# GpSimd instead of VectorE scales, shifts, rectifies and masks the even rows in the scan stretch

### What is the reference?

```python
out = jnp.concatenate([x[row], edge_attr], axis=1)
h = out @ W1a + b1a
h = jax.nn.relu(_bn(h, g1a, be1a))                 # _bn: over all edges
out = h @ W2a + b2a
out = jax.ops.segment_sum(out, col, num_segments=x.shape[0])   # col is sorted
out = jnp.concatenate([x, out], axis=1)
return _mlp(out, W1b, b1b, g1b, be1b, W2b, b2b)
```

### What was edited?

The three VectorE instructions on a group of even rows are gone from the loop, whose turns are now all alike. GpSimd works on the same tile with four instructions ahead of each group's adding gathers: a product with the broadcast scale, a sum with the broadcast shift, a maximum with zero, and a product with the mask column. Each waits for the one before, and the gathers wait for the fourth and, as before, for the stored chunks.

```diff
@@ -1462,9 +1462,23 @@
                     nc.gpsimd.indirect_dma_start(even_rows_n[:, i, :], None, even_table,
                                                  bass.IndirectOffsetOnAxis(ap=ends_i[:, i:i + 1], axis=0)
                                                  ).then_inc(s_even, 16)
+                def along(k):
+                    return scale_row[:, k, :].unsqueeze(1).broadcast_to([P, G, P])
+
+                pool.wait_ge(s_rowc, 1)
+                pool.wait_ge(s_even, 16 * NC)
                 for g in range(NG):
+                    here = slice(g * G, (g + 1) * G)
+                    z_part = even_rows_n[:, here, :]
+                    nc.gpsimd.tensor_tensor(z_part, z_part, along(0), ALU.mult).then_inc(s_evens, 1)
+                    pool.wait_ge(s_evens, 4 * g + 1)
+                    nc.gpsimd.tensor_tensor(z_part, z_part, along(1), ALU.add).then_inc(s_evens, 1)
+                    pool.wait_ge(s_evens, 4 * g + 2)
+                    nc.gpsimd.tensor_scalar(z_part, z_part, 0.0, None, ALU.max).then_inc(s_evens, 1)
+                    pool.wait_ge(s_evens, 4 * g + 3)
+                    nc.gpsimd.tensor_tensor(z_part, z_part, wide(take_z[:, here], G, P), ALU.mult).then_inc(s_evens, 1)
                     stored = nc.gpsimd.value_load(need_i[:, g:g + 1], min_val=3, max_val=C + 2)
-                    pool.wait_ge(s_evens, g + 1)
+                    pool.wait_ge(s_evens, 4 * g + 4)
                     pool.wait_ge(s_uc, stored)
                     sum_gathers(g)
 
@@ -1598,42 +1612,16 @@
                                                  run_sum[1 - k % 2][:, CE // 2 - 1:CE // 2],
                                                  ALU.mult, ALU.add).then_inc(s_sn, 1)
 
-                def along(k):
-                    return scale_row[:, k, :].unsqueeze(1).broadcast_to([P, G, P])
-
-                def normed(t, k):
-
-                    first = TURNS - NG
-                    here = bass.ds(t * G - first * G, G)
-                    z_part = even_rows_n[:, here, :]
-                    if k == 0:
-                        dve.wait_ge(s_even, 16 * NC)
-                        V(nc.vector.tensor_tensor(z_part, z_part, along(0), ALU.mult))
-                    elif k == 1:
-                        V(nc.vector.tensor_tensor(z_part, z_part, along(1), ALU.add))
-                    else:
-                        nc.vector.scalar_tensor_tensor(z_part, z_part, 0.0, wide(take_z[:, here], G, P),
-                                                       ALU.max, ALU.mult).then_inc(s_evens, 1)
-
-                def turn(t, ks, more=False):
-                    if more:
-                        dve_steps.enter(t, 2)
+                def turn(t, ks):
                     for k in ks:
                         if left(t, k) >= 1:
                             added(*following(t, k))
                         scanned(t, k)
-                        if more and k < 3:
-                            normed(t, k)
 
                 added(0, 0)
                 turn(0, range(4))
-                with dve.Fori(1, TURNS - NG) as t:
+                with dve.Fori(1, TURNS) as t:
                     turn(t, range(4))
-                dve_steps.base += dve_steps.k - (TURNS - NG) * 2
-                dve_steps.k = 0
-                with dve.Fori(TURNS - NG, TURNS) as t:
-                    turn(t, range(4), more=True)
-                dve_steps.leave(TURNS)
                 turn(TURNS, range(LEFT))
 
                 for g in range(NG):
```

### What did one profiled run look like?

The page is one execution under the profiler, slowest core; times in us unless marked ns, Lnnn a source line. Parts: engine busy times, 40 slices in busy tenths (PEclk is TensorE's granted clock), DMA queues, the critical chain, the costliest instruction groups (busy, mean ns, idle before and its releaser), DMA issues. The chain is left out here.

```text
span 4687.6 us, 51223 instructions
## 1 busy us (share of the span) xinstructions
PE 2832.4 (60%) x13018; PEld 1817.8 (39%) x13018; DVE 2255.9 (48%) x6973; ACT 1647.8 (35%) x3259; POOL 3349.3 (71%) x3445
## 2 busy tenths in 40 slices
PE   4444344444434444412888888888888888876668
PEld 3444333344433333411444333333333333333336
DVE  6666666666666666654212222221122222268996
ACT  4223333322233332222433333333333333346664
POOL 3777777777777777766777777777777777766553
PEclk7666666666666666655998988888888888865556
DMA  3222222222222122234555454444445444479994
GB/s 84 62 54 54 54 54 50 54 54 54 54 54 54 50 54 54 54 53 116 145 147 151 138 134 131 130 128 128 134 134 134 134 129 129 126 264 406 363 370 151
DMA packets 444678, 565.54 MB, mean 121 GB/s; under 512 B 308877, under 2 KB 325832, under 8 KB 419181
## 3 DMA queue, kind: packets, MB, share of 16 engines
q1 hardware_dynamic: 323548, 445.21, 29.3%
q0 software_dynamic: 120800, 120.01, 12.7%
q10 hardware_dynamic: 304, 0.03, 0.0%
HBM read 289.85 MB, written 275.14 MB: 121 GB/s over the span
## 5 line engine op out<-in xcount | busy, mean ns | idle before, releaser
L277 POOL DMA_INDIRECT work<-node_table,idx x1568 | 1485.9, 948 | 538.4 <-issue 465.0
L277 POOL DMA_INDIRECT big<-h_table,idx x1568 | 1479.5, 944 | 494.8 <-issue 474.9
L710 PE MATMUL banks<-tgt_n,big 128*128 128x98 f32 x3136 | 620.1, 389 | 899.2 <-ACT big L575 899.2
L1304 DVE BATCH_NORM_STATS2 work<-banks 128x512 f32 (+1 forms) x392 | 273.7, 699 | 1431.2 <-PE banks L1142 1431.2
L710 PEld LDWEIGHTS banks<-tgt_n,big 128*128 128x128 f32 x3136 | 603.7, 300 | 916.2 <-ACT big L575 916.2
L1234 ACT COPY big<-banks 128x512 f32<-128x512 f32 x392 | 403.4, 1029 | 900.4 <-PE banks L1146 898.6
L1142 PE MATMUL banks<-big,w1a 128*128 128x512 f32 x784 | 503.9, 730 | 39.6 <-ACT big L1229 37.3
L581 ACT ACTIVATE expo<-expd 128x32 f32<-128x32 f32 x98 | 22.5, 229 | 1366.0 <-DVE expd L647 1366.0
L659 DVE SCALAR_TENSOR_TENSOR work<-work,expo 128x65 f32<-128x65 f32 x1568 | 453.6, 289 | 74.9 <-ACT work L586 1.7
L1145 PE MATMUL banks<-big,w1a 128*128 128x512 f32 x784 | 458.5, 670 | 0.0
L1133 PE MATMUL banks<-ident,big 128*128 128x128 f32 x1568 | 274.6, 333 | 288.4 <-DMA big<-h_table,idx 287.6
(11 more groups left out here) (248 smaller groups left out, 3060.1 us busy)
## 6 DMA issues: line engine op xcount, KB each, us to landing
z_rows_d<-big SPq DMA_DIRECT2D x98, 1024.0 KB, 4.1
big<-z_rows_d SPq DMA_DIRECT2D x98, 1024.0 KB
att_sums<-work SPq DMA_DIRECT2D x98, 528.0 KB
even_table<-work SPq DMA_DIRECT2D x98, 512.0 KB
z_rows_d<-work SPq DMA_DIRECT2D x98, 512.0 KB, 7.1
big<-in_edge_attr_dram SPq DMA_DIRECT2D x97, 512.0 KB
work<-node_table,idx POOLq DMA_INDIRECT x1568
big<-h_table,idx POOLq DMA_INDIRECT x1568
```

What stands on the lines that cost most here:

```text
L277: nc.gpsimd.indirect_dma_start(tile, None, table_, bass.IndirectOffsetOnAxis(ap=idx[b][:, i:i + 1], axis=0)).then_inc(signal, 16)
L710: last = nc.tensor.matmul(scores_of(j), hot_t[:, j * P:(j + 1) * P], tgt_n[:, :], start=True, stop=True)
L1304: nc.vector.bn_stats(bn[:, n(q)], bank[2 + q % 2][:, :]).then_inc(s_zb[b], 1)
```

### How long did it take before?

| what | value |
|---|---|
| time, median of 3 | 4691.09 us (4690.51 to 4691.64) |
| the profiled execution: its own time, its span | 4689.54 us, 4687.6 us |
| busy over the span: TensorE, VectorE, ScalarE, GpSimd | 60%, 48%, 35%, 71% |
| scan stretch, about | 4166 to 4590 us from the span's start |
| pair sum (L1590) and scan (L1597) of a chunk | 1.22 us and 2.34 us |
| seven adding gathers of a group (L1387), first and last start | 4353.3 and 4625.1 us |
| landing of the last adding gather of groups 0 to 11, by the chain of waits | 4602.2 us |
| VectorE's node stage (L1644, L1647) on the chain | 4606.05 to 4637.75 us |

### What happened to the run time?

Slower: a run takes 1.2% more time than it did.

The changed kernel takes 4748.99 us (median of four runs, 4746.93 to 4750.12), the kernel before, with one more run beside it, 4691.36 us. The ratio is 1.0123, with a 95% interval from 1.0110 to 1.0136: 57.6 us slower, and outside the stated range of 4702 to 4744 us.

The account below looks back on a forecast made before the run. The prediction took the DMA engines to bind the scan stretch and GpSimd's queue to set the late groups' pace: node stage 34 us later, less some 4 us for faster chunks, 30 us slower, so 4720 us, range 4702 to 4744.

Parts of the forecast that it names:

- the sum of 30: Whole kernel: VectorE's node stage ends 34 us later, less some 4 us for faster chunks, so 30 us slower.
- The DMA engines bind the scan stretch: Scan stretch: DMA share stays above 1, so taking 45 us off VectorE returns only 0 to 6 us over 56 chunks.
- Four passes cost about 8.5 us per group: GpSimd's queue ahead of the adding gathers: four passes take 8.5 us, with some blocking by VectorE's pair sums.
- The bound from VectorE's own pass: GpSimd's passes: VectorE's 1.07 us per pass as lower bound, 4.3 us for four.
- the bound from GpSimd's 128-wide select at 293 ns: GpSimd's passes: seven times that width gives 2.05 us per pass, 8.2 us for four.
- The wait for stored chunks hides the passes up to group 6: GpSimd's queue: an 11.91 us wait at group 6 covers the passes; groups 7 to 11 then lose up to 5.5 us each.
- A pace of 24 us per group: GpSimd's late groups: it needs 24 us per group, while stored chunks let one go about every 18.5 us.
- the pace before: Late groups before the change: stored chunks let a group go about every 18.5 us, with 3 to 4 us of waiting.
- The delay of VectorE's node stage: End of the kernel: the node stage ends near 4672 instead of 4638 us, 34 us later.
- The 4 us taken off for faster chunks: Chunk loop: chunks some 0.1 us shorter with VectorE relieved, 0 to 6 us over 56, some 4 us counted.
- The forecast's way to a faster kernel: GpSimd's passes cost 4.3 us, mostly hidden, and a chunk falls from 4.53 to 4.38 us: 8 us less, 4683 us; chance 0.08.

### Why was the prediction wrong in the time, and what of it held?

The change costs 57.6 us. The main cause, 36 of them, is GpSimd's queue: four passes over a group's even rows stand in order ahead of the group's seven adding gathers (L1387), and from group 7 on, the eighth of 14, where they take 8.8 to 9.9 us per group, the waits for stored chunks are too short to hide them. It is shown by leaving the passes out (ratio to the kernel before on the same chip 1.0000, 0.9990 to 1.0009) and by giving the last eight groups back to VectorE: from the first even-row gather (L1462) to the end the traced execution of that kernel took 514.5 us, the kernel before 515.3, the changed one 551.5. The other 23 us come ahead of the changed code, as some 3200 gathers of 952 instead of 944 ns. The forecast was 4720 us, 4702 to 4744, and measured were 4748.99.

- **What failed is an unspoken step: that code ahead of the change keeps its time.** The prediction's sum had no term for it, and it was 23.2 us. The median gather took 952 ns instead of 944, in code that did not change, from the first edge stage on. With this term the sum of 30 would have been 53; its lack alone puts the measured time outside the range.
- **The DMA engines bind the scan stretch, so relieving VectorE brings little: the consequence was right, and it brought even less than forecast.** Up to 6 us were expected back, 4 went into the sum. With the passes done by nobody VectorE was busy 155.76 instead of 184.52 us in 200, the DMA engines moved 370 instead of 367 GB/s, and the kernel was no faster. That it is the DMA engines is argued from their share of 1.05, while VectorE was busy 78%, ScalarE 67% and TensorE 66% of that time; no run lightened their load.
- **Four passes cost about 8.5 us per group: nearly right, a little low.** With VectorE still at work it was 9.7 us from the end of one group's last gather to the next group's first one (4599.17 to 4608.89 us), at the end of the queue, with VectorE idle, 8.8 (4622.31 to 4631.13). The bound from VectorE's own pass, 4.3 us, was far off; the bound from GpSimd's 128-wide select at 293 ns, scaled by seven to 8.2 us, was close. The Trainium skill, GPSIMD Engine Reference, section 3.1, gives 4497 ns for a two-input add of 2048 values; scaled to 896 that is an estimate of 1.97 us. The trace agrees roughly: the three passes with two inputs had medians of 1.68, 2.10 and 2.68 us here.
- **The wait for stored chunks hides the passes up to group 6, and behind it GpSimd sets the pace: right.** With the 23.2 us taken off, group 6 started 2 us later than before and group 11 21 us later, at 4607.9 us; the forecast was 4609. The last gather was forecast to land at 4668 us and landed at 4688.7 - 23.2 = 4665.5. Some of this closeness is luck. A pace of 24 us per group was put together from 15.5 us of gathers and 8.5 of passes; groups 8 to 10 came every 23.6 to 23.8 us, made up of 13.8 to 14.0 and 9.7 to 9.9. And the pace before, read as 18.5 us with waits of 3 to 4, was 19.2 on average, with a wait of 8.6 us ahead of group 8.
- **The sum for this part: 30 us forecast, 36 measured.** The delay of VectorE's node stage, which ends the chain, was put at 34 us. The 4 us taken off for faster chunks never came: the chunk loop took 425.5 us before and 424.0 after (426.5 when the changed kernel was traced again), and once GpSimd sets the pace, faster chunks behind group 6 can't bring its last gather forward. 2 us more were missing: the forecast let 4 us pass from the last landing to the end of the node stage, and it was 8.5 (4688.7 to 4697.2).
- **The forecast's way to a faster kernel** needed passes as cheap as VectorE's and a chunk of 4.38 instead of 4.53 us. The passes cost twice that, and even their full removal gave no shorter chunk loop, 426.7 us.

What makes the gathers longer was narrowed down, not settled. Kernels with 12, 24 or 56 full-size passes of GpSimd between the even-row and the adding gathers had gathers of 952 ns; so had one with 56 passes only 18 values wide. Kernels with four full-size passes there, with 56 small ones behind the last adding gather, with one or two spare operations at the end, or with no passes at all had 944 to 947 ns and ratios of 0.9999 to 1.0001. So it is a step between 4 and 12 such instructions ahead of the adding gathers, with 56 of them it does not depend on their size, and neither VectorE's loop nor the mere presence of such operations brings it. Whether it comes from where the instructions lie in the program or from running them among the gathers was not tried, and what separates 944 from 947 ns is open too.

### What carries over to other kernels?

Work moved to an engine that feeds a later stage in order costs whatever the waits of that engine do not cover: compare the new work with the wait ahead of each group, 8.8 to 9.9 us against 3.4 to 3.8 for most late groups here, not with the engine's mean idle time. An engine that is busy 92% beside DMA engines at a share of 1.06 need not be the one to relieve; leave its work out once and see whether the stretch gets shorter. And when an engine issues thousands of short instructions one after another, compare their shortest and median length between two traces first: 8 ns on each was 40% of this loss.

### What did the runs show of the hardware?

- A gather that GpSimd makes the descriptors for has a very steady length in the second edge stage of one execution (940 to 983 ns before, 947 to 961 after), but code that comes later on the same queue can change it: 952 ns with three or more groups of passes between the even-row and the adding gathers, 944 ns (in two traces 947) without.
- A one-input maximum of 896 values on GpSimd took 2.45 us at its shortest and 3.31 at its longest; the product with the mask, with two inputs, took 1.68 and 2.52. The number of inputs did not set the length.
- VectorE's pair sum of two inputs from SBUF rose from 1.22 us to 1.43 and 1.53 on average while GpSimd's passes ran, and its scan, which reads its mask from PSUM, stayed at 2.34. The Trainium skill, SBUF — State Buffer, section "SBUF: two separate sides", says that a VectorE operation with two SBUF inputs and a GpSimd operation that reads SBUF exclude each other for the whole instruction. The trace agrees in that the pair sum grew and the scan did not. On VectorE's side this cost nothing, since the pair sums had slack: they stood idle 43 us in that time for ScalarE, and the chunk loop was no longer. On GpSimd's side it was not free: the four passes of groups 8 to 10 took 9.7 to 9.9 us with VectorE at work, those of groups 11 to 13 8.8 to 8.9 with VectorE's chunk loop over. The groups of VectorE of the changed kernel between 4343 and 4600 us, while the passes run:

```profile
L1611 DVE TENSOR_TENSOR_SCAN big<-banks,big 128x1024 f32<-128x1024 f32 x29 | 67.9, 2342 | 0.0
L1604 DVE TENSOR_TENSOR big<-big 128x1024 f32<-128x1024 f32 x30 | 43.0, 1433 | 22.9 <-ACT big L1489 22.9
L1604 DVE TENSOR_TENSOR work<-big 128x1024 f32<-128x1024 f32 x28 | 42.9, 1533 | 20.4 <-ACT big L1489 20.3
```

And two meetings of a pass and a pair sum in its timeline (start, us); the one that started first kept its usual length, the other was lengthened:

```profile
4536.00 1.68 POOL L1479 TENSOR_TENSOR late<-late,take_z 128x896 f32<-128x896 f32 x1
4536.27 2.49 DVE L1604 TENSOR_TENSOR work<-big 128x1024 f32<-128x1024 f32 x1 [0.40 <-ACT big L1489]
...
4553.82 1.23 DVE L1604 TENSOR_TENSOR work<-big 128x1024 f32<-128x1024 f32 x1 [1.29 <-ACT big L1489]
4553.89 3.09 POOL L1475 TENSOR_TENSOR late<-late,scale_row 128x896 f32<-128x896 f32 x1
```
